# The last five transfers of expert weights moved from SyncE's queue to ScalarE's, and to an earlier point

## The diff under test

`load_experts` takes the engine that issues. SyncE issues the first four and then only the maxima's transfers. ScalarE issues the other five, one after the other, in its own queue, ahead of its first task on V (`V:1`). In ScalarE's order that is after `rows:1,3`.

```diff
-LOADS = (4, 0, 0, 0, 0, 1, 2, 2, 0)
+FIRST_LOADS = 4
...
+        def load_experts(engine, k):
+            engine.dma_start(ew[:, k * XL:(k + 1) * XL], ew_in[:, k * XL:(k + 1) * XL]).then_inc(ew_in_s[(k + 1) // 2], 16)
+
...
-            for f, n in enumerate(LOADS):
-                if f:
-                    max_to_queries(f - 1)
-                for k in range(sum(LOADS[:f]), sum(LOADS[:f]) + n):
-                    load_experts(k)
+            for k in range(FIRST_LOADS):
+                load_experts(sp, k)
+            for f in range(len(PHASES)):
+                max_to_queries(f)
...
             def evacuate_v(n):
+                if n == 1:
+                    for k in range(FIRST_LOADS, NLOAD):
+                        load_experts(act, k)
                 written(act, "V", n)
```

More of the change, by code:

```diff
@@ L473, in load_turned @@
                 sp.dma_start(xT[:, P * TILE0[n]:P * TILE0[n + 1]], xT_in[:, P * TILE0[n]:P * TILE0[n + 1]]).then_inc(xT_in_s[n], 16)
-            def load_experts(k):
-                sp.dma_start(ew[:, k * XL:(k + 1) * XL], ew_in[:, k * XL:(k + 1) * XL]).then_inc(ew_in_s[(k + 1) // 2], 16)
             def max_to_queries(f):
```

## What the kernel has to compute

```python
x = x + _L0_attn_ref(_layernorm(x, axis=-1), W_Q, W_K, W_V, W_O)      # 16 heads, causal, rope
x = x + _L0_ffn_ref(_layernorm(x, axis=-1), router_w, router_bias, gate_w, up_w, down_w, sgate_w, sup_w, sdown_w)
# _L0_ffn_ref:
scores = jax.nn.softmax(flat @ router_w.T + router_bias, axis=-1)
topk_scores, topk_idx = jax.lax.top_k(scores, 4)                      # renormalised to sum 1
h = jax.nn.silu(jnp.einsum('nd,ehd->neh', flat, gate_w)) * jnp.einsum('nd,ehd->neh', flat, up_w)
expert_out = jnp.einsum('neh,edh->ned', h, down_w)
out = (expert_out at topk_idx * topk_scores).sum(axis=1) + jax.nn.silu(flat @ sgate_w.T) * (flat @ sup_w.T) @ sdown_w.T
```

## Baseline

| what | value |
|---|---|
| time, median of three runs | 134.04 us (133.63 to 134.2) |
| the profiled execution: span of its slowest core, core 6 | 134.8 us |
| the other seven cores in it | 129.7 to 130.8 us |
| granted TensorE clock, core 6 and the rest | 0.987 and 1.000 |
| busy share TensorE, VectorE, ScalarE, GpSimd | 94%, 74%, 63%, 42% |
| chain that ended last: TensorE, all transfers, VectorE, ScalarE | 80%, 9%, 3%, 3% |
| in it: transfer maxima<-mturned, transfer qbd<-maxima | 6%, 3% |
| transfers, 3.4 to 20.2 us: busy share, rate in slices of 3.4 us | 90% or more, 191 to 339 GB/s |
| the same, next two slices, to 26.9 us | 49 and 4 GB/s |

### One profiled run, no edit

How to read it: one execution, slowest core, us unless ns; L and a number is a source line. 1 busy time by engine, 2 the same in 40 slices (tenths; PEclk the granted TensorE clock), 3 DMA queues, 4 the chain that set the end, 5 groups by cost and what they waited for, 6 DMA issues and landing times.

```text
span 134.8 us, 4699 instructions; the slowest of 8 cores (129.7 to 134.8 us)
## 1 busy us (share of the span) xinstructions
PE 126.1 (94%) x1724; PEld 102.4 (76%) x1724; DVE 99.9 (74%) x314; ACT 84.3 (63%) x232; POOL 56.0 (42%) x127
## 2 busy tenths in 40 slices
PE   5979999859989999699999999999999999999993
PEld 5868999637667888578887787777888797678782
DVE  5248999957779999699999989787533788544550
ACT  3138999935593975495689485659850367719420
POOL 7345866715763466004514101439940100089100
PEclk9999999995999999999999999999999999999999
DMA  3999991000000000610940570000000000000000
GB/s 108 191 259 327 339 324 49 4 7 5 0 9 5 6 5 5 194 47 5 309 166 5 165 307 0 10 1 7 0 5 0 5 2 5 0 0 7 0 24 19
DMA packets 4614, 9.87 MB, mean 73 GB/s; under 512 B 1776, under 2 KB 2800, under 8 KB 4592
## 3 DMA queue, kind: packets, MB, share of 16 engines
q1 hardware_dynamic: 4592, 9.57, 22.7%
HBM read 9.31 MB, written 0.26 MB: 71 GB/s over the span
## 4 chain that ended last, share of the span: by engine, by line
PE 80%; DMA 9%; DVE 3%; ACT 3%; POOL 2%; issue 1%; POOLq 0%
PE ring L757 54%; PE acc L757 14%; DMA maxima<-mturned 6%; PE ring L812 4%; DMA qbd<-maxima 3%; PE ring L767 2%; PE ring L995 2%; PE ring L952 2%; ACT prob L662 1%; ACT square L635 1%; POOL qbd L566 1%; DVE masked L1105 1%; PE ring L864 1%; POOL preq L558 1%; ACT preq L647 0%
## 5 line engine op out<-in xcount | busy, mean ns | idle before, releaser
L662 ACT ACTIVATE prob<-ring 128x512 f32<-128x512 f32 (+3 forms) x96 | 40.2, 480 | 15.7 <-PE ring L757 13.5
L757 PE MATMUL ring<-qbd,kst 128*128 128x512 f32 (+2 forms) x96 | 30.9, 388 | 3.4 <-DMA qbd<-maxima 3.2
L1108 DVE TENSOR_REDUCE pmax<-ring 128x1 f32<-128x512 f32 x48 | 31.6, 679 | 2.1 <-PE ring L757 1.9
L757 PE MATMUL ring<-kst,qbd 128*128 128x512 f32 (+1 forms) x80 | 26.3, 397 | 0.4 <-POOL qbd L566 0.4
L578 POOL TENSOR_SCALAR_AFFINE_SELECT prob<-prob 128x64 f32<-128x64 f32 x64 | 16.0, 263 | 25.3 <-ACT prob L662 24.0
L757 PEld LDWEIGHTS ring<-qbd,kst 128*128 128x128 f32 x96 | 17.2, 193 | 8.4 <-DMA qbd<-maxima 3.8
L1105 DVE CUSTOM_DVE_ANT_0 masked<-ring,two 128x256 f32<-128x256 f32 (+1 forms) x32 | 17.4, 550 | 2.9 <-PE ring L757 2.8
L757 PEld LDWEIGHTS acc<-prob,vext 128*9 128x9 f32 x768 | 16.0, 92 | 3.9 <-issue 1.9
L757 PE MATMUL acc<-prob,vext 128*9 128x128 f32 (+7 forms) x768 | 18.5, 246 | 0.0
L757 PEld LDWEIGHTS ring<-kst,qbd 128*128 128x128 f32 x80 | 13.9, 190 | 3.0 <-POOL qbd L566 0.6
L532 POOL TENSOR_TENSOR rstd<-veps,mhalf 128x4 f32<-128x4 f32 (+2 forms) x7 | 6.3, 905 | 16.8 <-DVE veps L1053 13.7
(11 more groups left out here) (172 smaller groups left out, 221.1 us busy)
## 6 DMA issues: line engine op xcount, KB each, us to landing
ew<-ew_in SPq DMA_DIRECT2D x9, 768.0 KB, 5.8
xT<-xT_in SPq DMA_DIRECT2D x4, 256.0 KB, 5.8
two<-two_in SPq DMA_DIRECT2D x1, 304.0 KB, 7.4
one<-one_in SPq DMA_DIRECT2D x1, 208.5 KB, 3.4
three<-three_in SPq DMA_DIRECT2D x1, 162.0 KB, 7.5
two<-two_in SPq DMA_DIRECT2D x1, 130.0 KB, 4.8
xq<-xq_in SPq DMA_DIRECT2D x1, 128.0 KB, 3.3
xT<-xT_in SPq DMA_DIRECT2D x1, 128.0 KB, 4.4
```

Source lines behind the costliest of these rows:

```text
L662: act.activation(prob[:, u % NPROB, :, col0(u):], scores[:, :, col0(u):], ACT.Exp, scale=SCALE).then_inc(read_sem("scores", u), 1)
L757: return nc.tensor.matmul(o, a, b, start=start, stop=stop, skip_group_check=True)
L1108: dve.tensor_reduce(found, bank("max", q)[:, 0:w], AX, ALU.max).then_inc(read_sem("max", q), 1)
```

## Expected

It took TensorE to bound the kernel, busy 94% of the span. Terms of 2.3 and 2 us made 4.3, less some 0.6 given back: 134.0 + 3.7 = 137.7 us, 8 in 10 between 135.0 and 140.5.

## On the chip

Slower: a run takes 6.5% more time than it did.

The changed kernel takes 141.95 us, median of four runs (141.76 to 142.1), against 134.12 us, median of four, for the kernel before: a ratio of 1.0645 (95% interval 1.0577 to 1.0714). The ratios given here are the recorded ones, of fast executions alone, and can differ by some 0.6% from the quotient of two medians, which is 1.058 here. In its profiled execution (142.1 us) the cores span 138.3 to 140.4 us at a granted clock of 0.962 to 0.975, where before seven of eight stood at 1.000.

What follows compares the result with a forecast made beforehand.

Steps and rivals of the forecast that it cites:

- The direction and the place: Slower by over 0.5%, chance 0.85; the loss lies in the tight early stretch from V:1 to phase 0's maxima.
- TensorE bounds the kernel, and what delays it early comes out at the end: Whole kernel: TensorE is busy 94% of the span, so a delay of its early chain reaches the end nearly whole.
- ScalarE's issuing delays the key rows and phase 0's maxima, taken as 2.3 us: At V:1: five issues hold ScalarE 2 to 4 us, delaying key rows, phase 0's maxima and their transfer; taken as 2.3.
- The round trip of the maxima meets the new traffic, taken as 2 us: Phase 0: 3.8 MB in flight about 12 us from 18 slows the maxima 0.5 to 1.5 us each way; taken as 2.
- Waits overlap and the late phases are freed, 0.6 us given back: Some 0.6 us subtracted from the sum for overlapping waits and for late phases freed of traffic.
- The way to a faster kernel that I named: Cheap issuing, fair queues, early gap filled, TensorE's later 1.1 us maxima wait gone: 133.0 us; faster by over 0.5%, chance 0.07.

## Looking back

### Why the prediction was wrong

The direction and the place were right; the size was not. I forecast 137.7 us, 3.7 more than before, and the kernel takes 141.95, 7.8 more than its 134.12. The main cause: the early bulk transfers hold up the 16 KB write of phase 0's row maxima, which lands after 7.6 us instead of 2.4, and TensorE waits for it.

**TensorE bounds the kernel, and what delays it early comes out at the end.** Right. The starts of the eight cores shift by 8.5 us until phase 2's maxima, and the spans differ by 8.5 (medians 130.3 and 138.8).

**ScalarE's issuing delays the key rows and phase 0's maxima, taken as 2.3 us.** Roughly right: the five issues hold its queue for about 3 us, and the maxima are sent 1.8 us later (medians). With five issues of tiny transfers alone the median core spans 131.7 us, 1.4 more, and yet the kernel takes 134.26 us against 134.81, no difference, because its slowest core is no slower. This is not the main cause.

**The round trip of the maxima meets the new traffic, taken as 2 us.** This is the term that failed. The write of 16 KB lands after 7.6 us instead of 2.4 (medians), which is 5.2 us more; the read behind it is unchanged at 2.0, as the traffic is nearly over by then (ScalarE's queue at 41% from 32 to 33 us on core 5). I had allowed 0.5 to 1.5 us each way for small packets between large ones, a price that I had from no row. The trace shows more: with the other queue holding the transfer engines 92.5% busy, the first of the write's 144 packets moves only 3.8 us behind the issue, where in the kernel before it took 0.6 to 0.9 us, and the rest need over 3 us more instead of about 1. I had also let the new traffic start at 18 us and end at 30; ScalarE's queue moved little before 20, while SyncE's own four transfers still held the engines, and went on to about 34. The Trainium skill's page "DMA: Bandwidth & Descriptors", section "Issuing engines are not separate DMA queues", says that transfers issued by different engines run on the same 16 transfer engines and interleave. The trace agrees for the later part: on core 5 both queues move packets in each microsecond from 29 to 32 us (53 of SyncE's beside 61 of ScalarE's in the first), and with the second queue the rate, 321 to 343 GB/s, stays that of the single one before (324 to 339). With five tiny transfers issued at the same place, and no early traffic, the write landed after 2.35 us, so it is the traffic and not the issuing that holds it up. With all nine large transfers issued by SyncE at the start and none by ScalarE the kernel took 144.01 us, with a write leg of 11.4 us; there the write stood behind them in its own queue.

**Waits overlap and the late phases are freed, 0.6 us given back.** Wrong: nothing came back. TensorE had no wait for weights in the late phases, as the prediction said, and from the sending of phase 2's maxima to the end core 3 takes 95.75 us against 95.72. The way to a faster kernel that I named, 1.1 us from a second wait for the maxima, rested on core 6 alone; the other seven cores had no such wait. It came from phase 4's write, which took 4.1 us there with nothing of bulk in flight (144 packets in the queue, 8 GB/s), so emptying the queue couldn't take it away.

**A term that the sum didn't have: the clock.** TensorE stands still for 5.7 to 6.2 us and is granted 0.50 of its clock (the level of 1.2 GHz) for several us behind the wait, up to about 41 us on core 5. The stretch from the first scores to phase 2's maxima takes 9.3 us instead of 7.8 (medians), 1.5 us more. With 48 idle transposes put into the wait, the five cores that stayed at full clock needed 7.8 us for it again. The page "TensorE: Matmul & The Clock Gate" of the Trainium skill, Part 1, says that this gate has two levels, half and full. The windows that lie wholly on one side of a change, at 0.50 and 1.00, agree. The kernel before showed the effect on the very core that I read: it waited 2.1 us there, was granted 0.72 in the 4.5 us that followed, and took 8.97 us for the same stretch where its seven neighbours took 7.8. Its window, core 6 of the kernel before (span, length, busy times, granted clock, share of transfers, GB/s):

```profile
28.48:33.00 4.52, 4.36 (x23) 3.04 (x27) 2.62 (x7) 3.22 (x9) 1.55 (x5) 0.72 0.02 5
```

So 1.8 + 5.2 + 0.0 + 1.5 = 8.5 us on a typical core. The measured time grew by 7.8, less than that, and the likely reason is that it goes by the slowest core: in the kernel before that one stood 4 us over the median in the profiled execution (134.8 against 130.3), in the changed kernel 1.6 us (140.4 against 138.8).

What stays open: why the first of the write's packets moves only some 4 us behind the issue. In the changed kernel SyncE's own queue was empty by then, so it doesn't wait behind SyncE's earlier transfers. With two large transfers early in place of five the leg was 5.1 us and the kernel took 137.23, against 135.62 for the kernel before on the same chip, so the amount of traffic counts; there SyncE's own transfers still had packets ahead of the write, and what each part costs wasn't isolated. That ScalarE would be a free issuer at a better place wasn't shown either: issued late, the transfers met phase 5's maxima and the kernel took 138.2 us, 2.4% more than before.

### What to carry to other kernels

A short transfer that the bounding engine waits for has to be kept clear of bulk traffic in every queue, also in one of another engine; before moving bulk loads, lay their time in flight (bytes by the rate of the profile) over the issue times of such transfers, and don't size the cost of a collision by the short transfer: here 16 KB took 5.2 us more. The loads behind the maxima looked late, but there no maxima met them that TensorE waited for; moved a little earlier, one of them met phase 5's. And where TensorE will stand still for longer than it did, look up in the windows what it is granted after the waits that it has already, and add that to the sum.

### What the runs showed of the hardware

- The first write of row maxima, 16 KB to memory in 144 packets, landed after 2.3 to 2.4 us on seven cores with the engines nearly idle, after 7.2 to 7.9 us beside a second queue that kept them 92.5% busy (core 5), and after 11.1 to 12.3 us behind 3.5 MB in its own queue. Beside the second queue its first packet moved 3.6 to 4.5 us behind the issue.
- The same write varies without bulk traffic too: 1.4 to 1.5 us in most later phases of the kernel before, 3.9 and 4.1 us in two phases on its core 6, 3.0 to 3.6 us in the last phase of the changed kernel. Why is open.
- The time to issue didn't depend on the size of the transfer here: five issues of 768 KB took ScalarE's queue 2.7 to 3.1 us over the cores, five of 8 KB 2.3 to 3.3 us, both while SyncE's earlier transfers were still running. Issued one at a time in the middle of the kernel, a transfer of 768 KB took 0.33 to 0.38 us to issue.
- A wait of 2.4 us in the middle of the kernel was followed by a clock of 0.50 for the next 5 us, while on another core of the same execution one of 2.2 us was not. With the transposes in the wait, a wait of 1.4 us was followed by the fall on one core and not on another.
